# Routed expert rows that carry their share, six groups of tiles, and results of two tiles as 4 KB rows

**Trace summary.** One profiled execution on the slowest core, in us unless ns is written; L12 is line 12 of the kernel. 1 busy time (PEld: TensorE's weight loads), 2 busy tenths in 40 slices (PEclk: granted clock), 3 DMA queues, 4 the chain that ended last, 5 costly groups with the idle time before them and its releaser, 6 DMA issues.

```text
span 539.9 us, 21592 instructions
## 1 busy us (share of the span) xinstructions
PE 473.8 (88%) x7697; PEld 365.5 (68%) x7697; DVE 416.0 (77%) x1268; ACT 324.5 (60%) x833; POOL 358.6 (66%) x564
## 2 busy tenths in 40 slices
PE   3766999999999999999999998899999999998830
PEld 2653666666667666666766665578989999987720
DVE  7486599898999989899999988766765555469836
ACT  2473767766676676767767675546555565555410
POOL 5333658888888888888888886328785555465430
PEclk9987999999999999999999998979999999999975
DMA  7910011111212122121211101233744433368938
GB/s 206 248 32 18 19 33 38 60 54 49 63 49 83 59 69 74 49 63 39 70 44 56 41 32 36 72 101 100 214 137 137 132 119 123 121 193 276 317 124 286
DMA packets 49463, 54.48 MB, mean 101 GB/s; under 512 B 6821, under 2 KB 45135, under 8 KB 49360
## 3 DMA queue, kind: packets, MB, share of 16 engines
q1 hardware_dynamic: 42880, 36.28, 23.8%
q0 software_dynamic: 6480, 16.82, 8.4%
HBM read 29.57 MB, written 23.90 MB: 99 GB/s over the span
## 4 chain that ended last, share of the span: by engine, by line
PE 53%; DVE 27%; issue 8%; DMA 6%; ACT 3%; SPq 2%; POOL 1%; POOLq 0%; DVEq 0%; ACTq 0%
DVE negmax L730 12%; PE logit_banks L1510 10%; PE bank L1366 6%; PE logit_banks L1529 5%; PE logit_banks L1326 5%; PE qkv_banks L1275 5%; DVE ropes L715 4%; PE logit_banks L1334 4%; DMA y_in<-result_rows 3%; PE qkv_banks L1286 3%; PE qkv_banks L1266 3%; PE bank L1486 2%; DVE rden L737 2%; DMA xres<-in_L_ffn_W_dram 2%; PE qkv_banks L1316 1%
## 5 line engine op out<-in xcount | busy, mean ns | idle before, releaser
L658 POOL DMA_INDIRECT result_rows<-blocks_io,blk_dest x71 | 70.4, 991 | 64.5 <-POOL blk_dest L651 28.9
L625 POOL DMA_INDIRECT routed_rows<-xs,slots x64 | 65.9, 1030 | 16.8 <-issue 16.8
L730 DVE TENSOR_REDUCE negmax<-logit_banks 128x16 f32<-128x1024 f32 x64 | 75.0, 1213 | 2.1 <-PE logit_banks L1307 2.1
L1135 ACT ACTIVATE late<-logit_banks 128x1024 f32<-128x1024 f32 x64 | 62.0, 1021 | 15.5 <-PE logit_banks L1334 15.5
L632 POOL TENSOR_TENSOR ropes<-rope_a,ropes 128x512 f32<-128x512 f32 x32 | 41.1, 1285 | 34.7 <-DVE ropes L715 34.7
L1013 DVE TENSOR_TENSOR gated<-xn,logit_banks 128x176 f32<-128x176 f32 x71 | 23.9, 336 | 49.0 <-ACT xn L1229 42.4
L737 DVE RECIPROCAL rden<-bank 128x256 f32<-128x256 f32 x32 | 55.9, 1747 | 2.3 <-PE bank L1359 2.3
L1229 ACT ACTIVATE xn<-logit_banks 128x176 f32<-128x176 f32 x71 | 22.5, 317 | 53.6 <-PE logit_banks L1510 53.6
L1510 PE MATMUL logit_banks<-w_hi,x_hi 128*128 x142 | 47.5, 334 | 7.9 <-DVE x_lo L1024 5.9
L616 POOL TENSOR_TENSOR mid<-mid,mask 128x512 f32<-128x512 f32 x44 | 44.8, 1038 | 11.8 <-ACT mid L1116 11.8
L1510 PE MATMUL logit_banks<-w_lo,x_hi 128*128 x142 | 45.9, 323 | 0.0
(11 more groups left out here) (226 smaller groups left out, 1353.0 us busy)
## 6 DMA issues: line engine op xcount, KB each, us to landing
blocks_io<-routed_rows SPq DMA_DIRECT2D x71, 128.5 KB, 2.8
y_in<-result_rows SPq DMA_DIRECT2D x32, 256.0 KB, 4.4
x_sb<-in_x_dram SPq DMA_DIRECT2D x32, 128.0 KB, 2.1
out_dram<-o_sb SPq DMA_DIRECT2D x16, 256.0 KB, 3.9
ctx_sb<-in_ctx_dram SPq DMA_DIRECT2D x32, 64.0 KB, 2.6
blocks_io<-in_L_ffn_W_dram SPq DMA_DIRECT2D x4, 512.0 KB, 7.3
mid<-mT SPq DMA_DIRECT2D x128, 4.0 KB
routed_rows<-pad_row SPq DMA_DIRECT2D x15, 128.5 KB, 3.2
```

Of the source, the lines that this page charges most:

```text
L625: nc.gpsimd.indirect_dma_start(routed[:, :], bass.IndirectOffsetOnAxis(ap=slots[:, t.slot(TR), k:k + 1], axis=0), xs[:, t.slot(TR), k, :], ...
L658: nc.gpsimd.indirect_dma_start(results[:, :], bass.IndirectOffsetOnAxis(ap=blk_dest[:, b.slot(RB):b.slot(RB) + 1], axis=0), y_sb[:, b.slot ...
L730: V.tensor_reduce(negmax[:, t.par, 16 * half:16 * half + 16], ps_s[:, 1024 * half:1024 * half + 1024].rearrange("p (h k) -> p h k", k=N), ...
L1135: S.activation(pT[:, 1024 * half:1024 * half + 1024], ps_s[:, 1024 * half:1024 * half + 1024], ACT.Exp, scale=SCALE).then_inc(exp_done, 1)
```

**Starting point.**

| what | value |
|---|---|
| time, median of 3 runs | 539.72 us (539.54 to 542.92) |
| profiled execution, its own time | 541.64 us |
| its span | 539.9 us |
| mean granted TensorE clock | 0.963 of full speed |
| TensorE matmul busy | 473.8 us (88%) |
| VectorE busy | 416.0 us (77%) |
| ScalarE busy | 324.5 us (60%) |
| GpSimd busy | 358.6 us (66%) |
| chain that ended last | TensorE 53%, VectorE 27%, issue 8%, DMA 6%, ScalarE 3% |
| `y_in` from `result_rows` | 32 transfers of 256 KB, median 4.4 us to landing |
| `out_dram` from `o_sb` | 16 transfers of 256 KB, median 3.9 us |

**Reference program.**

```python
def _L0_ffn_ref(x, Wg, W1, W2, W3):
    scores = jnp.einsum('btd,ed->bte', x, Wg)
    topk_s, topk_i = jax.lax.top_k(scores, 2)
    probs = jax.nn.softmax(topk_s, axis=-1)
    ...
    for e in range(E):
        h = silu(x @ W1[e].T) * (x @ W2[e].T)
        y = y + w[..., e:e + 1] * (h @ W3[e].T)
    return y
x = x + attention(layernorm(x), ctx, pos, pos)      # 4096 tokens of 256, context of 128
x = x + _L0_ffn_ref(layernorm(x), Wg, W1, W2, W3)   # 8 experts, hidden width 176
```

**Modification.** Five things change together.

- A routed row gets one more element, the token's share for that expert. It is computed per tile as one half plus or minus half a Tanh of the (halved) score gap; ScalarE multiplies by it where it copies a block's result out of PSUM.
- The table of blocks has six groups of tiles, ending at tiles 12, 16, 20, 24, 28 and 32; the first 17 blocks are full ones of the first 12 tiles. It is computed with one block per partition and moved to the first partition by two small DMAs each time.
- Results lie so that one unit of two tiles is 128 rows of 4 KB.
- Units are added from block 41 on (loaded from step 37), one every 2 to 3 blocks as their group is complete; four of 16 come behind the last block in VectorE's order.
- An addition of a unit is two operations of 128x512 without a weight.

```diff
-    T1 = 20
+    GROUPS = (12, 16, 20, 24, 28, T)
+    T1, NG = GROUPS[0], len(GROUPS)
     FULL = 2 * T1 - E + 1
...
+        def blocks_before(g):
+            return min(2 * g + E - 1, NBLK)
+        load_at = []
+        for v in range(UNITS):
+            ready = blocks_before(group_of(v)) + 6
+            load_at.append(max(ready, load_at[-1] + 2, load_at[0] + 5 * v // 2) if load_at else ready)
...
             def load_results(v):
-                wait_past(sp, o_done, 2 * v - 6)
-                for k in range(2):
-                    sp.dma_start(y_in[:, v % 4, k],
-                                 back[k, v * 2 * P:(v + 1) * 2 * P, :].rearrange("(a p) d -> p a d", p=P))\
-                        .then_inc(y_back[v % 4], 16)
+                if starts_group(v):
+                    for n in range(RB):
+                        sp.wait_ge(y_out[n], 16 * len(range(n, blocks_before(group_of(v)), RB)))
+                wait_past(sp, o_done, v - 3)
+                sp.dma_start(y_in[:, v % 4].rearrange("p a k d -> p (a k d)"), back[v]).then_inc(y_back[v % 4], 16)
...
                 if c == FULL:
-                    sp.wait_ge(rest_done, 1)
+                    sp.wait_ge(rest_in, 32)
                     sp.wait_ge(pad_in, 16 * E)
...
+                if c == FULL - 1:
+                    sp.wait_ge(rest_done, 2)
+                    sp.dma_start(row_i[0:1, FULL:NBLK], rest_i[FULL:NBLK, 0:1]).then_inc(rest_in, 16)
+                    sp.dma_start(exp_i[0:1, FULL:NBLK], rest_i[FULL:NBLK, 1:2]).then_inc(rest_in, 16)
...
             def take_dest(b):
...
-                nc.gpsimd.tensor_copy(blk_dest[:, b.slot(RB):b.slot(RB) + 1], xb[:, b.slot(RB), D:RW])\
+                nc.gpsimd.tensor_copy(blk_dest[:, b.slot(RB):b.slot(RB) + 1], xb[:, b.slot(RB), D:D + 1])
+                nc.gpsimd.tensor_copy(blk_w[:, b.slot(RB):b.slot(RB) + 1], xb[:, b.slot(RB), D + 1:RW])\
                     .then_inc(dest_done, 1)
...
             def mark_choices(t):
                 dve.wait_ge(route_step, t.times(4, 2))
+                V.tensor_tensor(gap[:, t.n:t.n + 1], top8[:, t.n, 1:2], top8[:, t.n, 0:1], ALU.subtract)\
+                    .then_inc(gap_done, 1)
...
             def combine(v):
...
-                for a in range(2):
-                    t = 2 * v + a
-                    V.scalar_tensor_tensor(y_half[:, a], y_in[:, u, 0, a], wtop[:, 0, t:t + 1], xres[:, t, :],
-                                           ALU.mult, ALU.add).then_inc(half_done, 1)
...
+                V.tensor_tensor(y_half, y_in[:, u, :, 0], xres[:, 2 * v:2 * v + 2, :], ALU.add).then_inc(half_done, 1)
...
+                V.tensor_tensor(o_sb[:, u], y_in[:, u, :, 1], y_half, ALU.add).then_inc(o_done, 1)
...
+            def set_shares(t):
+                act.wait_ge(gap_done, t.n + 1)
+                S.activation(lean[:, t.par:t.par + 1], gap[:, t.n:t.n + 1], ACT.Tanh, scale=rstd[:, t.n + 6, 1:2])\
+                    .then_inc(lean_done, 1)
+                act.wait_ge(lean_done, t.n + 1)
+                for k in range(2):
+                    ins = S.activation(xs[:, t.slot(TR), k, D + 1:RW], lean[:, t.par:t.par + 1], ACT.Identity,
+                                       bias=half_of[:, 0:1], scale=k - 0.5)
+                ins.then_inc(x2c_done, 1)
...
             def copy_y(b):
...
-                S.activation(y_sb[:, b.slot(RB), :], ps_y[b.par][:, 0:D], ACT.Copy).then_inc(y_copied, 1)
+                act.wait_ge(dest_done, b.n + 1)
+                S.activation(y_sb[:, b.slot(RB), :], ps_y[b.par][:, 0:D], ACT.Copy,
+                             scale=blk_w[:, b.slot(RB):b.slot(RB) + 1]).then_inc(y_copied, 1)
```

More of the change, by code:

```diff
@@ L178, in xattn_ffn_kernel @@
         region = sb("region", [P, E])
+        region_g = sb("region_g", [P, NG, E])
+        gap = sb("gap", [P, T])
+        lean = sb("lean", [P, 2])
+        half_of = sb("half_of", [P, 1])
+        blk_w = sb("blk_w", [P, 8])
         dest_i = sb("dest_i", [P, T, 2], I32)
@@ L221, in xattn_ffn_kernel @@
[L221 to L224, removed]
+        cnts = sb("cnts", [P, NG, E])
+        ups = sb("ups", [P, NG, E])
+        half_down = sb("half_down", [P, E])
+        full_end = sb("full_end", [P, E + 1])
+        full_cnt = sb("full_cnt", [P, E])
+        full_skip = sb("full_skip", [P, E])
+        full_past = sb("full_past", [P, E])
+        full_jump = sb("full_jump", [P, E])
@@ new lines, in xattn_ffn_kernel @@
+        full_row = sb("full_row", [P, 1])
+        full_exp = sb("full_exp", [P, 1])
+        full_i = sb("full_i", [P, 2], I32)
+        cnt_i = sb("cnt_i", [1, E], I32)
+        prior = sb("prior", [P, NG, E])
+        seg_cnt = sb("seg_cnt", [P, NG * E])
+        seg_end = sb("seg_end", [P, NG * E])
+        seg_from = sb("seg_from", [P, NG * E + 1])
+        seg_skip = sb("seg_skip", [P, NG * E])
+        seg_past = sb("seg_past", [P, NG * E])
+        seg_jump = sb("seg_jump", [P, NG * E])
@@ L225, in xattn_ffn_kernel @@
+        seg_over = sb("seg_over", [P, 1])
+        rest_base = sb("rest_base", [P, 1])
+        rest_row = sb("rest_row", [P, 1])
+        rest_exp = sb("rest_exp", [P, 1])
+        rest_i = sb("rest_i", [P, 2], I32)
         kqT_third = sb("kqT_third", [P, 512])
         blk_dest = sb("blk_dest", [P, RB], I32)
[L227 to L231, removed]
         with ExitStack() as startup:
@@ L403, in blocks, with group_of, units_loaded, units_combined @@
             for c in range(first, NBLK + after):
-                if prepare and c > RB and c < NBLK and (c - 2) % RB == 0:
+                if prepare and c > RB and c < NBLK and ((c - 2) % RB == 0 or c == FULL - 1):
                     prepare(c - 2)
                 body(do, Turn(0, c, RB))
-        def unit_at(c):
-            first = EARLY + 10
-            return [v for v in range(T1 // 2) if first + (7 * v) // 5 == c]
+        def group_of(v):
+            return min(g for g in GROUPS if g >= 2 * v + 2)
+        def blocks_before(g):
[4 more added lines that the diff above has]
+            load_at.append(max(ready, load_at[-1] + 2, load_at[0] + 5 * v // 2) if load_at else ready)
+        def units_loaded(c):
+            return [v for v in range(UNITS) if load_at[v] == c]
+        def units_combined(c):
+            return [v for v in range(UNITS) if load_at[v] + 4 == c]
+        def starts_group(v):
+            return v == 0 or group_of(v) != group_of(v - 1)
         def pad_experts(eng, first):
@@ L482, in body @@
                 load_ffn(t.c)
+                if t.c == T1 + 9:
+                    sp.wait_ge(full_done, 2)
+                    sp.dma_start(row_i[0:1, 0:FULL], full_i[0:FULL, 0:1]).then_inc(full_in, 16)
+                    sp.dma_start(exp_i[0:1, 0:FULL], full_i[0:FULL, 1:2]).then_inc(full_in, 16)
             pipeline(body)
-            back = results.rearrange("(k r) d -> k r d", k=2)
+            back = results.rearrange("(v p r) d -> v p (r d)", p=P, r=4)
             def load_block(b):
@@ L496, in load_results, with move_units @@
             def load_results(v):
-                wait_past(sp, o_done, 2 * v - 6)
-                for k in range(2):
-                    sp.dma_start(y_in[:, v % 4, k],
-                                 back[k, v * 2 * P:(v + 1) * 2 * P, :].rearrange("(a p) d -> p a d", p=P))\
-                        .then_inc(y_back[v % 4], 16)
+                if starts_group(v):
[3 more added lines that the diff above has]
+                sp.dma_start(y_in[:, v % 4].rearrange("p a k d -> p (a k d)"), back[v]).then_inc(y_back[v % 4], 16)
             def store_unit(v):
-                sp.wait_ge(o_done, 2 * v + 2)
+                sp.wait_ge(o_done, v + 1)
                 sp.dma_start(out_rows[v * 2 * P:(v + 1) * 2 * P, :].rearrange("(a p) d -> p a d", p=P), o_sb[:, v % 4])\
                     .then_inc(o_stored[v % 4], 16)
-            sp.wait_ge(full_done, 1)
+            sp.wait_ge(full_in, 32)
             for par in range(TR):
[L510 to L517, removed]
+                sp.wait_ge(scattered[par], 32 * len(range(par, T1, TR)))
+            def move_units(it):
+                for v in units_loaded(it):
                     load_results(v)
-                for v in unit_at(c - RB - 2):
+                for v in units_combined(it - 1):
                     store_unit(v)
@@ L533, in _ @@
                     pad_experts(sp, E // 2)
-                move_units(c)
[L536 to L545, removed]
+                if c == FULL - 1:
+                    sp.wait_ge(rest_done, 2)
+                    sp.dma_start(row_i[0:1, FULL:NBLK], rest_i[FULL:NBLK, 0:1]).then_inc(rest_in, 16)
+                    sp.dma_start(exp_i[0:1, FULL:NBLK], rest_i[FULL:NBLK, 1:2]).then_inc(rest_in, 16)
+                move_units(c - RB - 1)
+            for c in range(NBLK - RB - 1, load_at[-1] + 6):
+                move_units(c)
             for u in range(4):
@@ L1046, in ffn_body @@
                     take_counts()
-                rest_blocks(b.c - JOIN - 2)
```

(17 more changed lines are left out.)

155 lines of the change are left out of this document (55 added, 100 removed).

**Effect.** The edit hardly moved the run time (-0.44%).

| | before | after |
|---|---|---|
| time, median of 20 runs each | 543.6 us (539.54 to 546.92) | 541.18 us (535.65 to 543.48) |
| ratio to the kernel before | 1 | 0.9956, 95% interval 0.9935 to 0.9978 |
| span of the profiled execution | 539.9 us | 541.4 us |
| TensorE, VectorE, ScalarE busy | 473.8, 416.0, 324.5 us | 478.0, 409.6, 352.2 us |
| loads of results | 32 of 256 KB, median 4.4 us | 16 of 512 KB, median 5.3 us |

About 0.4% faster, where I had forecast 1.5%, 531.5 us. The twenty runs of the kernel before have a median of 543.6 us; the three known ahead of the prediction, 539.72 us, were at its fast side.

What follows compares the result with a forecast made beforehand. VectorE was taken to bound attention, TensorE the expert blocks until additions share VectorE, and the last stretch to be serial. Terms -9 -4 +3 +2 -1 +1 = -8 us gave about 531.5 us, range 525.5 to 537.5.

Steps and rivals of the forecast that it cites:

- The end: Serial stretch after the last result lands: only two units left behind it, near 9 us instead of 18.06, 9 us less.
- The seam of the two tables: Expert stage at block 17: waits for the tables, two small transfers and the pads, 1 us more.
- Units over blocks 41 to 68: Late expert blocks: twelve lighter units spread out lose about half of the 7.3 us lost to ten dense ones, 4 us less.
- Attention: Attention stage: one small VectorE operation added per tile where VectorE is nearly always busy, about 3 us more over 32 tiles.
- Tables of ScalarE: Last two tiles' Tanh between Silu operations: table changes cost 5.1 us of ScalarE, partly hidden, 2 us more.
- Shorter tables: Computing the tables of blocks: they get shorter, 1 us less.
- The slower side: Attention tiles: Tanh and Exp swap tables in every tile, 2.56 us more on ScalarE each, about 590 us; held unlikely.
- The softer miss: A stall at block 17 and more waiting per tile, giving 537 us.
- within 1%: Whole kernel: time within 1% of the kernel before, chance 0.20, beside 0.73 for faster and 0.07 for slower.

Runs made afterwards that it cites:

- the fastest kernel: Changed kernel with groups from tile 14, units added six blocks after their load, and the added register load at step 20 left out: 531.47 us, ratio 0.9774.

**Why the prediction was wrong.**

I had forecast 8 us less than 539.72 us; the kernel gained about 0.4%, 543.6 to 541.18 us in medians of 20 runs. The main cause is the seam, the place where the blocks begin that need the second table. I had priced it at 1 us, and it cost 6.3 us, which ate most of the 8.5 us that the end gained as forecast. The stage times below are of one profiled execution each, cut at the Silu of blocks 0, 14, 40 and 70; the five executions with the same seam put its cost at 6.3 to 7.0 us.

- **The end, right in size and in its parts.** I had said 9 us less because only two units are loaded behind the last landing. From the last Silu to the end the time fell from 25.92 to 17.42 us, 8.5 us. From the first of the two loads to the end I had priced about 9 us (3 for the load, 1.3 per unit, 2.6 behind the last addition) and it took 9.2 (3.4, 1.6 and 2.7). The cause is the number of loads that wait for the last landing: with all six held back, and the new layout and additions kept, the end was 25.94 us. The 4 KB rows alone gave at most 1.1 us in the kernel before.
- **The seam of the two tables: the step that failed.** I had put down 1 us for block 17 waiting for table, transfers and pads. Blocks 14 to 40 took 61.46 instead of 55.19 us, 6.3 us more. Steps 16 to 18 took 13.65 us, where three undisturbed ones take 6.0, and of the 7.7 us above that, 7.4 come from three things. (A step is the time from the Silu of one block to that of the next, 1.99 us undisturbed.) First, a wait of 2.05 us for block 17. SyncE issues eight pads (5.0 us) between the loads of blocks 16 and 17 in both kernels, which the kernel before bore without a wait; the changed one adds two table transfers with their landing (4.6 us, 388.35 to 392.93), and SyncE's lead over TensorE did not last that long. Moving or splitting the pads, or computing the table sooner, moved the gap but did not shrink blocks 0 to 40 by more than 0.3 us. Second, a load of ten registers on TensorE just before the seam, which I had not priced at all although the full diff contains it: 2.25 us idle. Third, the granted clock fell to 0.50 right behind, for 6.8 us (397.7 to 404.5), 6.2 of them at work, which is by estimate 3.1 us lost. In the same steps the kernel before loses 1.4 us at its regular register load, which leaves no gap of its own in the changed one; so the difference is 6.3 us. The added load by itself, without a fall of the clock, made a step 2.75 us longer when put into the kernel before, and 2.55 us longer in the changed kernel with the pads issued earlier. With the first group ending at tile 14, so that the seam lies at block 21, the wait for the block was gone and blocks 14 to 40 took 58.85 us. With units added later as well they took 58.94 us, and with the added load taken out on top 54.84 us.
- **Units over blocks 41 to 68: 4 us that did not come.** I had expected 4 us less, since twelve lighter additions are spread thinner. Blocks 40 to 70 took 2.1 us more (71.80 against 69.67), or 1.0 us more as a mean of five executions against three, which is no more than the spread; a gain there was not. Two things were wrong. I had read 7.3 us lost between 475 us and the last block as the price of ten units, but TensorE's register loads stand in that stretch too: the steps of blocks 58 and 66 took 3.15 and 4.29 instead of 1.99 us, 3.5 us of the 7.3, and the changed kernel has them as well. And I had counted VectorE's work only. The load of a unit now takes 5.3 us to land (one of 512 KB) instead of 4.4 (each of 256 KB), the addition follows four blocks after it in VectorE's order, and VectorE sat 6.3 us in six waits before it (4.2 us in four before the change), holding back the gating of the next block, the product that follows the Silu. Adding six blocks after the load instead of four brought 71.80 down to 67.16 us, below the 69.67 of before. By the whole time that edit gave less, 0.9956 to 0.992, about 2 us, and 0.9884 to 0.9811, about 4 us, on top of the later seam.
- **Attention: 3 us that did not come.** I had taken VectorE's 155 ns for a small operation as a cost on every tile, since VectorE was almost always busy. The subtraction takes 159 ns, yet the time per tile was 9.489 us after and 9.550 us before, and 9.540 against 9.544 us as means of ten executions with shares and four without. Busy is not the same as bound.
- **Tables of ScalarE: 2 us, measured as none.** After the first Silu no table is loaded although two Tanh lie between Silus; Exp and Tanh share one as well. By the Trainium skill, page "ScalarE: Activation LUTs", section "Table sets: the hidden batching unit", exp and tanh are in one set; the trace agrees, and shows the same for Silu and Tanh. The shares' small operations still make the steps of blocks 1 and 4 0.7 us longer each; over blocks 0 to 14 0.2 to 1.0 us of it were left (31.3 to 32.1 against 31.09 us without them).
- **Shorter tables: 1 us less, hardly there.** The steps of blocks 8 to 14, where VectorE computes the second table, took 15.2 us before and 14.9 us after. No run took this apart.
- **The base.** The three runs known ahead were faster than the later median by 3.9 us (539.72 against 543.6), which moved the forecast time as well, though not the ratio. From 543.6 us the forecast would have been 535.6 us, still 5.6 us too fast.
- **The slower side** that I had named, a table swap in every tile, did not happen. The softer miss, "a stall at block 17 and more waiting per tile, giving 537 us", was half true: the stall came, the waiting per tile did not. I had given "within 1%", where the result fell, a chance of 0.20.

Two corrections, a seam four blocks later without the added register load, and additions six blocks after their load, turn the same idea into 531.47 us, ratio 0.9774 (0.9725 to 0.9823). That this is the forecast time is chance: the forecast had neither correction in it.

Open: why the register load takes so long where it was added. It took 2.4 to 2.9 us by its own record at steps 16 and 20, and 1.0 to 1.8 us at the regular ones, which make a step 1.0 to 1.4 us longer, but the last regular one, at step 66, took 1.2 to 3.3 us. The added loads also begin at entry 14 or 18 of the list, the regular ones at multiples of eight; no run tells whether that, the transfers under way or something else decides. Open too is why the clock fell behind some idle stretches and not behind others.

**What to carry to other kernels.**

When a change makes a table, a count or a pad due earlier, add up what the issuing queue must do in series between the last item that is known without it and the first that needs it, and compare that with the lead of the queue at that point. Here 6.6 us between two loads were harmless and 10.6 us were not. Moving such work within a queue that has no lead only moves the hole; moving the seam removed the wait. Look as well for register loads on the engine that bounds the stage: they are in no list of busy time, and one of them was worth 2.75 us. And price every transfer that an in-order engine waits for by its landing, not only by the engine's own work: two blocks more of distance were worth 4.6 us in the stage and 2 to 4 us of the whole here.

**What the runs showed of the hardware.**

- Loading ten values from SBUF into TensorE's registers cost 2.75 us in the kernel before (4.76 instead of 1.99 us for that step), and TensorE stood idle for 2.5 us of it. The load's own record says 2.87 us there, 2.42 us at the added load of after, and 1.08 us as the median of all in after.
- After idle stretches of 2.1 and 2.3 us close together the granted clock fell to 0.50, the level of 1.2 GHz, and stayed there for 6.8 us (397.7 to 404.5 us of after). After one idle stretch of 2.3 us it fell for 3.4 us in the kernel with groups from tile 14 and units later. After one of 2.5 us in the kernel before with one more register load, of 2.8 us in the fastest kernel and of 2.3 us at block 16 with the pads issued earlier it stayed at 1.00. So the length of the idle stretch alone does not tell.
- A scale read from a tile instead of none makes a 128x256 copy out of PSUM 89 ns longer on ScalarE, 474 against 385 ns (section 5 of the two profile pages). The Trainium skill, page "ScalarE: Activation LUTs", section "What ACT_TABLE_LOAD costs", gives about 93 ns for each such operand; the trace agrees. It cost no time: a step stayed at 1.99 us.
- The first tile's `rden` operation came between 62.0 and 68.1 us over the profiled executions of all kernels; of the six whose windows I read, the granted clock in 40 to 60 us was 0.83 in the four where it came by 65.3 us and 0.65 to 0.67 in the two where it came at 67.4 and 68.1 us. That is the spread that a difference of 2 us must be found in.
